# A graph attention layer and a mixture of experts in one launch: the pass over the first pair of windows without experts, pairs one chunk earlier, and another order of the statistics in the first part

**Profiler page.** One profiled execution on the slowest core, in us unless ns is written; L12 is line 12 of the kernel. 1 busy time (PEld: TensorE's weight loads), 2 busy tenths in 40 slices (PEclk: granted clock), 3 DMA queues, 4 the chain that ended last, 5 costly groups with the idle time before them and its releaser, 6 DMA issues.

```text
span 1254.8 us, 21403 instructions
## 1 busy us (share of the span) xinstructions
PE 1077.5 (86%) x4886; PEld 782.5 (62%) x4887; DVE 791.2 (63%) x2156; ACT 504.5 (40%) x1491; POOL 587.3 (47%) x613
## 2 busy tenths in 40 slices
PE   5798999993055999999999998997899799696898
PEld 2355455551033877877877877875678576484687
DVE  7826499994344676576676675676566667565552
ACT  3455322221033344345345345345443536335342
POOL 1113000003677776654564564564866577775000
PEclk9899999997567999999999999999899899898899
DMA  7565767664653334322332232332333333337000
GB/s 249 166 171 183 198 233 241 254 256 133 167 177 100 107 97 112 90 82 75 86 86 75 81 94 75 82 90 75 96 108 90 84 96 104 100 96 88 3 2 14
DMA packets 74394, 147.96 MB, mean 118 GB/s; under 512 B 23257, under 2 KB 47999, under 8 KB 70895
## 3 DMA queue, kind: packets, MB, share of 16 engines
q0 software_dynamic: 25664, 71.30, 22.2%
q1 hardware_dynamic: 34127, 42.60, 10.7%
q10 hardware_dynamic: 14432, 31.95, 7.5%
HBM read 105.77 MB, written 40.05 MB: 116 GB/s over the span
## 4 chain that ended last, share of the span: by engine, by line
PE 54%; POOL 8%; issue 7%; DVE 2%; ACT 1%; DMA 1%; ACTq 0%; DVEq 0%; POOLq 0%
PE ph L1065 17%; PE py L1079 16%; PE psh L1136 15%; POOL G_third L943 4%; POOL G_second L943 2%; POOL G_first L943 2%; PE psW L1097 1%; ACT G_first L1236 1%; PE psW L1113 1%; PE psh L1024 1%; DMA G_first<-node_rows,ir 1%; PE psW L1106 0%; DVE xo L1385 0%; PE psh L1020 0%; PE psS L1045 0%
## 5 line engine op out<-in xcount | busy, mean ns | idle before, releaser
L1079 PE MATMUL py<-w2s,hT 128*128 128x256 f32 x1024 | 243.0, 380 | 0.0
L1065 PE MATMUL ph<-hacc,w1s 128*128 (+1 forms) x1024 | 242.6, 382 | 0.1
L506 PE MATMUL psf<-wsb,xnT 128*128 128x512 f32 x480 | 234.5, 616 | 0.0
L1385 DVE SCALAR_TENSOR_TENSOR xo<-py,comb,xo 128x256 f32 (+1 forms) x256 | 112.6, 480 | 184.2 <-PE py L1079 182.7
L1079 PEld LDWEIGHTS py<-w2s,hT 128*128 128x128 f32 x1024 | 193.4, 190 | 25.7
L1065 PEld LDWEIGHTS ph<-hacc,w1s 128*128 128x128 f32 x1024 | 189.6, 190 | 30.9 <-issue 5.7
L1204 ACT ACTIVATE hT<-ph,b1s 128x256 f32<-128x256 f32 x256 | 107.0, 468 | 237.6 <-PE ph L1065 237.6
L943 POOL DMA_INDIRECT G_third<-node_rows,ir x168 | 178.9, 1065 | 50.2 <-issue 49.0
L943 POOL DMA_INDIRECT G_second<-node_rows,ir x168 | 176.5, 1051 | 50.5 <-issue 48.5
L943 POOL DMA_INDIRECT G_first<-node_rows,ir x168 | 172.8, 1028 | 50.0 <-issue 48.1
L451 ACT COPY fsb<-psf 128x512 f32<-128x512 f32 x120 | 70.4, 586 | 153.0 <-PE psf L506 146.6
(11 more groups left out here) (255 smaller groups left out, 1330.8 us busy)
## 6 DMA issues: line engine op xcount, KB each, us to landing
node_rows<-fsb ACTq DMA_DIRECT2D x24, 1040.0 KB, 4.8
dlb<-slot_targets SPq DMA_DIRECT2D x33, 512.0 KB, 4.1
node_rows<-fsb ACTq DMA_DIRECT2D x5, 1024.0 KB, 6.5
residual_rows<-xt SPq DMA_DIRECT2D x5, 768.0 KB, 4.6
xin<-residual_rows SPq DMA_DIRECT2D x15, 256.0 KB, 2.8
out_dram<-xo SPq DMA_DIRECT2D x14, 256.0 KB
xt<-in_x_dram SPq DMA_DIRECT2D x4, 768.0 KB, 5.1
G_first<-node_rows,ir POOLq DMA_INDIRECT x192
```

Source lines behind the costliest of these rows:

```text
L506: mm = eng.matmul(feature_bank(t, c)[:, :], xnT[:, t % TR, k, :], wsb[:, k, 2 * c:2 * c + 2, :].rearrange("p r d -> p (r d)"), start=(k == ...
L1065: mm = eng.matmul(ph[e % 2][:, hh * J * P:(hh + 1) * J * P] .rearrange("p (j n) -> p j n", j=J), w1s[:, k, e, hh * P:(hh + 1) * P], hacc[: ...
L1079: mm = eng.matmul(py[e % 2][:, j * D:(j + 1) * D], hT[:, e % 2, hh, j, :], w2s[:, hh, e, :], start=(hh == 0), stop=(hh == KD - 1))
L1385: eng.scalar_tensor_tensor(acc, py[e % 2][:, j * D:(j + 1) * D], comb[:, bass.ds(r * J + j, 1), e], acc, ALU.mult, ALU.add).then_inc(s_ya, 1)
```

**Old kernel.**

| quantity | value |
|---|---|
| median of 3 runs | 1260.26 us (1259.1 to 1262.24) |
| the profiled execution | 1256.92 us, its span 1254.8 us |
| TensorE matmuls (PE) | 1077.5 us busy, 86% |
| VectorE (DVE) | 791.2 us busy, 63% |
| GpSimd (POOL) | 587.3 us busy, 47% |
| ScalarE (ACT) | 504.5 us busy, 40% |
| expert matmuls, line 1065 and line 1079 | 242.6 and 243.0 us |
| feature matmuls, line 506 | 234.5 us |
| indirect DMAs issued at line 943 | 504, each 1.03 to 1.07 us on GpSimd |

**Reference program.**

```python
h0 = layernorm(x)
feat_all = jnp.einsum('ni,rhid->rnhd', h0, conv_weights)        # 8 relations x 4 heads x 64
el = jnp.sum(feat_all[edge_type, src] * attn_l[edge_type], -1)
er = jnp.sum(feat_all[edge_type, dst] * attn_r[edge_type], -1)
e = leaky_relu(el + er, negative_slope=0.2)
m = segment_max(e, dst); ex = jnp.exp(e - m[dst])
alpha = ex / segment_sum(ex, dst)[dst]
x = x + segment_sum(alpha[..., None] * feat_all[edge_type, src], dst) + h_bias

tokens = layernorm(x)
rw, re = top_k(softmax(tokens @ router_w.T), 2); rw = rw / rw.sum(-1)
combine = zeros((N, 8)).at[arange(N)[:, None], re].set(rw)
out = x + tokens
for e in range(8):
    hid = gelu(tokens @ w1[e] + b1[e], approximate=False)
    out = out + combine[:, e:e + 1] * (hid @ w2[e] + b2[e])
```

**Modification.** Three things are changed. In the second part the pass over pair 0 is a copy of the code without the expert work, reached by a branch on the pair's number at run time, and the semaphores that the experts would have raised start higher; three memsets that cleared the data of that pass fall away. A pair is now allowed by the window of the chunk's last pair of slots in place of its first slot. In the first part ScalarE evaluates one square root ahead of everything, the turning of tiles 2 and 3 stands two feature steps later, and VectorE's order of statistics (`moments`, `inverse`), counts and folds is another.

```diff
--- before.py
+++ after.py
@@ -257,7 +259,13 @@
             def nth(tiles, c):
-                return list(tiles)[c:c + 1]
+                return list(tiles)[c:c + 1] if c >= 0 else []
+
+            def turn_slot(t, c):
+                return c - 2 if t == 0 else c
+
+            def norm_slot(t, c):
+                return c - 1 if t == 1 else c
...
@@ -421,6 +429,7 @@
                     eng.wait_ge(s_const, 2)
+                    eng.activation(primed[:, :], epsv[:, 0:1], ACT.Sqrt, bias=epsv[:, 0:1]).then_inc(s_prime, 1)
                     for t in range(2):
...
@@ -441,7 +450,7 @@
                             eng.wait_ge(s_fl, t - EARLY + 1)
                         for c in range(4):
-                            for u in nth(turned_at(t), c):
+                            for u in nth(turned_at(t), turn_slot(t, c)):
                                 copy_turned(u)
...
@@ -450,7 +459,7 @@
                             eng.copy(fsb[:, b, 2 * c:2 * c + 2, 0:D],
                                      feature_bank(t, c)[:, :].rearrange("p (r d) -> p r d", r=2)).then_inc(s_fa, 1)
-                            for u in nth(turned_at(t + 1), c):
+                            for u in nth(turned_at(t + 1), norm_slot(t, c)):
                                 normalize(u)
...
@@ -616,23 +625,23 @@
                     do(eng.tensor_copy(dst_w[:, :], dst_i[:, :]))
                     moments(1)
-                    counts(1, 4)
                     inverse(1)
-                    counts(4, 12)
+                    counts(1, 6)
+                    moments(2)
+                    counts(6, 8)
+                    inverse(2)
                     for c in range(4):
                         eng.wait_ge(s_w[c], 16)
-                    fold(0, 0)
-                    fold(0, 1)
-                    eng.engine_nop().then_inc(s_wa, 1)
-                    moments(2)
-                    fold(1, 0)
-                    inverse(2)
-                    fold(1, 1)
-                    eng.engine_nop().then_inc(s_wa, 1)
-                    counts(12, NW)
+                    for n in range(2):
+                        for k in range(KD):
+                            fold(n, k)
+                        eng.engine_nop().then_inc(s_wa, 1)
+                    counts(8, 12)
+                    moments(3)
+                    counts(12, 16)
+                    inverse(3)
+                    counts(16, NW)
                     eng.engine_nop().then_inc(s_cnt, 1)
-                    moments(3)
-                    inverse(3)
                     moments(4)
...
@@ -703,7 +712,7 @@
                                          nprod[:, :].rearrange("p (g n) -> p g n", n=CP2), AX, ALU.add))
-                    do(eng.scalar_tensor_tensor(nprod[:, 0:NC], nprod[:, 0:NC], 32.0, winrow[:, 0:SLOTS:C],
+                    do(eng.scalar_tensor_tensor(nprod[:, 0:NC], nprod[:, 0:NC], 32.0, winrow[:, C - 2:SLOTS:C],
                                                 ALU.mult, ALU.add))
...
@@ -909,24 +918,30 @@
             WV = 4
-            def pairs(eng, done, hi, body):
+            def one_pair(eng, done, v, window):
+
+                with eng.If(v < 1):
+                    window(0, 0, False)
+                    eng.reg_add(done, done, 1)
+                with eng.Else():
+                    v = nc.s_assert_within(v, 1, NV - 1, skip_runtime_bounds_check_because="a later pair")
+                    window(v, v)
+                    eng.reg_add(done, done, 1)
+
+            def pairs(eng, done, hi, window):
                 lo = eng.snap(done, min_val=0, max_val=NV - 1)
                 with eng.If(lo < (hi >> 1)):
-                    body(nc.s_assert_within(lo, 0, NV - 1, skip_runtime_bounds_check_because="a pair of windows"))
-                    eng.reg_add(done, done, 1)
-
-            def last_pairs(eng, done, body):
+                    one_pair(eng, done, lo, window)
+
+            def last_pairs(eng, done, window):
                 with eng.Fori(eng.snap(done, min_val=0, max_val=NV), NV) as v:
-                    body(nc.s_assert_within(v, 0, NV - 1, skip_runtime_bounds_check_because="a pair of windows"))
+                    one_pair(eng, done, v, window)
             with nc.Block() as block:
                 @block.gpsimd
                 def _(eng):
-                    eng.memset(comb[:, 0:J, :], 0.0).then_inc(s_z, 1)
-                    eng.memset(combs[:, :], 0.0).then_inc(s_z, 1)
                     eng.memset(onesr[:, :], 1.0).then_inc(s_z, 1)
-                    eng.memset(xo[:, 0, :, :], 0.0).then_inc(s_z, 1)
...
@@ -1080,18 +1095,20 @@
                             mm.then_inc(s_y, 1)
-                        up(0)
+                        if experts:
+                            up(0)
                         for e in range(X):
-                            if e + 1 < X:
-                                up(e + 1)
-                            down(e)
-
-                            if e == 0:
+                            if experts:
+                                if e + 1 < X:
+                                    up(e + 1)
+                                down(e)
+
+                            if experts and e == 0:
                                 eng.wait_ge(s_cm, r + 1)
                                 for j in range(J):
                                     tr = eng.transpose(psC[:, j, :], combs[:, j, :], ident[:, :])
                                 tr.then_inc(s_ct, 1)
-                            if e == 1:
+                            if experts and e == 1:
                                 eng.wait_ge(s_cc, r + 1)
...
@@ -1140,7 +1157,7 @@
                                 steps[q // 3](c + 1)
                         close_cell()
-                        pairs(eng, done, now & 31, lambda v: window(v, v))
+                        pairs(eng, done, now & 31, window)
...
@@ -1194,17 +1211,19 @@
                         eng.activation(warm[:, :], zrow[0:1, 0:1], ACT.Gelu, bias=zrow[0:1, 0:1]).then_inc(s_warm, 1)
-                    def window(r, v=None):
-                        load_gelu()
+                    def window(r, v=None, experts=True):
+                        if experts:
+                            load_gelu()
                         for e in range(X):
-                            eng.wait_ge(s_y, r * X + e + 1)
-                            eng.wait_ge(s_h, r * X + e + 1)
-                            for hh in range(KD):
+                            if experts:
+                                eng.wait_ge(s_y, r * X + e + 1)
+                                eng.wait_ge(s_h, r * X + e + 1)
+                            for hh in range(KD if experts else 0):
                                 eng.activation(hT[:, e % 2, hh, :, :].rearrange("p j n -> p (j n)"),
                                                ph[e % 2][:, hh * J * P:(hh + 1) * J * P],
                                                ACT.Gelu, bias=b1s[:, e, hh:hh + 1]).then_inc(s_ge, 1)
-                            if e == 1:
+                            if experts and e == 1:
                                 eng.wait_ge(s_ct, r + 1)
...
@@ -1271,16 +1290,20 @@
                     eng.engine_nop().then_inc(s_sv, 5)
                     eng.engine_nop().then_inc(s_cm, 1)
-                    eng.engine_nop().then_inc(s_ge, 4)
-                    eng.engine_nop().then_inc(s_y, 2)
-                    eng.engine_nop().then_inc(s_ya, 4)
+                    eng.engine_nop().then_inc(s_ge, 4 + 2 * X)
+                    eng.engine_nop().then_inc(s_y, 2 + X)
+                    eng.engine_nop().then_inc(s_h, X)
+                    eng.engine_nop().then_inc(s_ya, 4 + YA)
+                    eng.engine_nop().then_inc(s_ct, 1)
+                    eng.engine_nop().then_inc(s_cc, 1)
+                    eng.engine_nop().then_inc(s_b2, 1)
                     eng.memset(hacc[:, :, :], 0.0).then_inc(s_z, 1)
                     done = eng.alloc_register("windows_done")
                     eng.reg_mov(done, 0)
                     K = 15
                     eng.memset(ends[:, :, 0:1], -BIG).then_inc(s_st3, 1)
                     eng.memset(begs[:, :, C:C + 1], -BIG).then_inc(s_st3, 1)
-                    eng.wait_ge(s_z, 5)
+                    eng.wait_ge(s_z, 2)
...
@@ -1376,6 +1399,8 @@
                         def add(e):
+                            if not experts:
+                                return
                             eng.wait_ge(s_y, r * X + e + 3)
...
@@ -1507,7 +1534,7 @@
                             for q in range(1, 3):
                                 weigh(c + 1, (b + 1) % DEPTH, q)
-                        pairs(eng, done, info & 31, lambda v: window(v, v))
+                        pairs(eng, done, (info >> 5) & 31, window)
```

More of the change, by code:

```diff
@@ L162, in gnn_moe @@
             stf = sb("stf", [P, 6, NW + 1], F32, c1)
+            primed = sb("primed", [P, 1], F32, c1)
             slot_id = sb("slot_id", [P, SB, 1], F32, c1)
```

(3 more changed lines are left out.)

**Effect.** Faster: a run takes 1.7% less time than it did.

The kernel with the change took 1239.22 us (median of 4 runs, 1236.87 to 1239.45) against 1260.24 us before; the ratio is 0.9827, 95% interval 0.981 to 0.9844. The gain is 21.0 us of medians. The profiled executions differ by less, 1256.92 against 1239.45 us, with spans of 1254.8 and 1237.6 us.

A forecast was written before the change was run, and what follows sets the result against it. TensorE was taken to set the pace in the first part, GpSimd's nearly continuous gathers late in the second. 1260.3 - 12 (stops) - 1 (memsets) - 14.3 (waits) = 1233 us, 8 times in 10 between 1219 and 1246.

The forecast's parts named there:

- two waits: Second part, GpSimd's waits for TensorE after 935.20: 11.70 and 2.64 us both go, 14.3 us saved.
- the memsets: Memsets no longer stand ahead of GpSimd's gathers: 1 us saved.
- two stops of TensorE: First part, TensorE's waits for tile 2 and before 38.78: about 5 and 7 us saved, 12 in all.
- The removed 30.6 us of TensorE's pass: Second part, first pass: its 30.6 us reach only later chunks; chunks 2 to 10 begin when they did.
- The refill behind chunk 13: Second part, GpSimd's gate at 935.20: it does not move by itself.
- What follows the last gathers: End of the kernel: the last chunk, one pair and the last experts stay as they were.
- about half of the removed work is lost to gathers: Second part: of the 30.6 us taken from TensorE, about half is lost because GpSimd's gathers are nearly continuous.
- The rival: Windows' doubled code: a third of 8.53 us for each of 14 pairs, first part's gain lost; 1286 us, slower 0.05.

**Why the prediction was right in its direction, and too low by 6 us.**

The main cause of the measured gain of 21.0 us is two savings that lie ahead of the stretch where GpSimd's gathers set the pace (from about 929 us to their end): the new order of the first part, 9.9 us by itself (1249.86 us), and the pass over the first pair without experts, 13.6 us by itself (1246.15 us). Both together, without the earlier pairs (a pair allowed one chunk sooner), took 1237.54 us, as fast as the whole change's 1239.22 us within the intervals. By these medians the first part gave 9.9 us where the prediction had 12, and the second part the remaining 11.1 us where it had 14.3 for two waits and 1 for the memsets.

Point by point, with what the prediction said first:

- The first part gains 12 us by removing two stops of TensorE. Mechanism right, size off. Both stops went, tile 6 was turned 12.4 us earlier, and TensorE reached the first logits some 14 us earlier (41.7 against 56.1 us). But the folds of the attention weights, which these logits need, ended 3.6 us later than before, and TensorE stood 4.67 us for them until 46.35 us and ran its next four feature matmuls in 3.50 us instead of 1.9. The prediction had no term for what stands behind the statistics. 9.6 us arrived at the first gather. This is the first mis-sized term: 12, measured 9.6. Asking for the table of the square root early did what it was meant to: ScalarE's load of 1.28 us starts at 0.76 us instead of 4.88. The Trainium skill, ScalarE: Activation LUTs, section What ACT_TABLE_LOAD costs, states about 1283 ns for it; the trace agrees.
- 1 us comes from the memsets that no longer stand ahead of the gathers. Wrong: from the last gather of the first part to the first of the second it takes 5.30 us before (326.58 to 331.88) and 5.25 us after (317.05 to 322.30). Nearly all of it, 4.2 and 4.3 us, lies ahead of the first memset that is left in either kernel; from there to the gather it takes 1.09 and 0.98 us.
- The removed 30.6 us of TensorE's pass do not reach the end as such, since each pair also moves one chunk earlier. Right: chunks 2 to 10 began 6.9 to 3.7 us earlier than before, as they did with the new order of the first part alone (7.0 to 3.6 us), and behind them chunks 14 and 16 began 33 and 36 us earlier (973.4 to 940.4, 1043.5 to 1007.1), chunk 13 only 6.0 us earlier (928.2 to 922.2).
- The refill behind chunk 13 (GpSimd may fill that buffer again once TensorE has used it) doesn't move by itself, only by what the first part gives. Right within the spread of single traces: it came 6.1 us earlier (929.1 against 935.2) where the first gather had come 9.6 us earlier. With the new order of the first part alone, whose second part is that of before, 8.5 us at the first gather had shrunk to 4.5 us at this refill in the same way. Against that kernel, which shares its first part, the whole change has it 1.6 us earlier. The pass over the first pair cost nothing where it stands now: chunk 1 ended at 402.8 us with it and at 403.0 with the first part alone, where no pass lies ahead of chunk 1.
- GpSimd's two waits behind that refill go, 14.3 us. The waits went in full. But the sum took GpSimd's own pace as fixed, and the same 144 gathers took 6.0 us more. From the refill to the start of GpSimd's last half chunk of gathers it was 191.3 us instead of 199.9, 8.6 us gained; against the kernel with the new first part alone, it was 8.2 us. This is the second mis-sized term and the largest: 14.3, measured 8.6. Of the 144 gathers 30 took over 1.2 us instead of 25, up to 2.57 us where 0.95 is usual. All 30 and all 25 overlap with three kinds of VectorE's instructions, which the last section names. The gathers that overlap with them sum to 24.7 us above 0.95 us each with the change, and to 19.2 us before, so 5.5 of the 6.0 us lie there. That these instructions are the cause is read from the overlap; no run changed them.
- What follows the last gathers stays. Nearly: from the start of the last half chunk to the end it was 117.2 us instead of 119.7.

Read from the two traces, the sum is -9.6 at the first gather, +3.5 from there to the refill behind chunk 13, -8.6 to the last half chunk and -2.5 to the end: -17.2 us, the difference of the spans, where the prediction had -27.3. The medians differ by 21.0, so some of the missing 10 us is the spread of single traces.

The prediction's claim that about half of the removed work is lost to gathers was right in kind. Two kernels that leave out the experts of one more pair show it directly: 12 us taken from TensorE behind chunk 17 left the time at 1239.48 us, and the same 12 us behind chunk 5 made it 1231.72 us. TensorE has 54% of the chain that ended last and is 85% busy, and still 12 us of its work behind chunk 17 cost nothing.

The rival, doubled code that makes the windows slow to reach at about 2.8 us for each of 14 pairs, did not come true: the passes with experts inside the loop follow their chunk within 0.8 us, and the one behind the loop after 2.07 us of idle time. A price of the size it named does show elsewhere. Behind the six chunks without a pair (10, 13, 15, 16, 18 and 19) TensorE stood 2.4 to 3.8 us, where before, at 1057.50 us, it went on at once. What that cost in the end no run separates; 12 us of TensorE's work behind chunk 17 cost nothing.

What the prediction did not see is that the earlier pairs add nothing that shows beside the other parts, though alone they gave 5.3 us (1254.47 us). It credited GpSimd's two waits to the change as a whole. Without the earlier pairs one wait of 11.69 us stays, but the refill behind chunk 13 comes 9.8 us sooner: the pass over the first pair then stands behind chunk 1, where TensorE gets from one chunk to the next in 18.1 us instead of 31.1.

**What to carry to other kernels.**

Take a producer with a ring of buffers (here GpSimd's gathers, three chunks deep) that has slack in one stretch of a loop and none in a later one. Time saved on the consumer then counted only ahead of the last wait of the producer for it. Find that wait in the producer's timeline, and price a change by how far it moves that wait plus the waits that it removes behind it; the consumer's busy share and its share of the chain say nothing about that. And when a blocking step is moved ahead of another, look at who waits for the other: here the statistics came earlier, and TensorE stopped at the folds instead.

**What the runs showed of the hardware.**

The loop's return cost TensorE time where no work was queued ahead of it. Behind a chunk without a pair TensorE stood idle at the return for 8.99 us (881.20, ahead of chunk 12) and for 8.53 us (1082.93, ahead of chunk 18), in the kernel before, and the profile names nothing that it waited for. Behind chunk 16, also without a pair but with no return, it went on at once:

```profile
1057.50 0.28 PE L1020 MATMUL psh<-zero 1*128 1x260 bf16 x1
```

With the change the return ahead of chunk 12 lies behind a pair:

```profile
875.57 0.28 PE L1035 MATMUL psh<-zero 1*128 1x260 bf16 x1 [1.50 <-issue]
```

So a pair of windows ahead of a return hid most of it. With the pairs sent earlier and nothing else changed, the delay of TensorE against the kernel before fell from 17.9 us at the end of chunk 9 to 11.6 us at the start of chunk 13, across one such return, and the kernel took 1254.47 us, less than before, where a sum without this term had it at 1267. Two rows don't fit. In the two kernels that run the first pair's pass without experts but allow the pairs as before, TensorE stood 7.46 us (1143.66) and 7.25 us (1138.27) ahead of chunk 20, where no return lies, and the profile names no reason. That the return is the cause of the idle time is therefore a reading of rows, not shown by a run that removes it. The Trainium skill, Advanced Engine Details and Errata, section Control Flow Timing, gives about 51 ns for a branch and 108 ns for a compare and branch. No row here shows a single branch; the returns of this loop, over a body of three chunks with their pairs, show far more.

The other unexpected number is the spread of GpSimd's gather instructions. In the loop over chunks their median is 0.95 us in both kernels, but the longest are 2.21 us before and 2.57 us after, and the sum over the same 504 instructions rose from 528.2 to 538.9 us. Three kinds of VectorE's instructions lie beside the long ones: TENSOR_TENSOR that builds the one-hot tables (`OH`), that weights the gathered rows (`G`), and that adds the residual rows (`xr<-xr,xin`). Before, 140 of the 504 gathers overlap with one of these by more than 0.05 us. All 76 gathers over 1.2 us are among them, and the longest of the other 364 took 1.18 us, though VectorE was at other work beside many of those. With the change it is 83 of the 84 over 1.2 us, and 462 of 466 in the six kernels of the experiments. So a gather that met such an instruction took up to 1.6 us more, and a change that only shifts the two engines against each other can make the gathers slower or faster in sum. This is read from where the rows lie; no run here moved VectorE's work alone.
